# Every 512 KB row transfer of a fused attention and FFN kernel is cut into two halves of 64 partitions

## The chip, the cores and the metric

The kernel runs on the 8 cores of one Trainium2 chip. Each core has TensorE (matmul), VectorE (DVE), ScalarE (ACT), GpSimd (POOL) and SyncE (SP), which here issues all the transfers; the 16 DMA engines of a core carry them. The metric is the device time in microseconds of the slowest core.

## The reference, cut to what matters

```python
def attn(x, Wr, Wk, Wv, Wo, decay, ln_w):       # x: (4, 4096, 1024)
    r = sigmoid(x @ Wr.T); k = x @ Wk.T; v = x @ Wv.T
    log_decay = log(clip(sigmoid(decay), 1e-7))
    scale = exp(t * log_decay)
    cum = cumsum(k * v / clip(scale, 1e-10), axis=time)
    y = rmsnorm(r * cum * scale, ln_w)
    return y @ Wo.T

def ffn(h, W, b, lora_down, lora_up, down_aux, up_aux):
    lilora = up_aux @ (lora_up @ (lora_down @ down_aux))
    return h @ W.T + b + h @ lilora.T

x = x + attn(layernorm(x), ...)
x = x + ffn(layernorm(x), ...)
```

## The kernel before

Each of the 4 sequences is given to two cores; a core owns 2048 rows of it (x_own) and also reads the first 2048 rows (x_pre), from which it computes the running sum that its own half starts with. The program is written as five instruction streams by hand. A wait is an instruction of its own in front of the one that needs it (L909), and VectorE and GpSimd also wait for their own previous instruction each time (L907). SP works its stream in order, so a transfer that waits holds up every one behind it.

Everything large comes in pieces of 128 rows of 1024 floats, 512 KB, with a row on each of the 128 partitions:

- Prologue, to about 103 us. `ln_chunk_p1` loads one of 16 chunks of x_pre into one of three buffers in turn (xt0, xt1, x1tc, which the profile calls xt and x1tc), takes its statistics on VectorE (L312, L314, L316), turns them into scale and bias on ScalarE (L323, L328) and VectorE (L333) and applies them on ScalarE (L347). `ln_chunk_p2` transposes the chunk on TensorE into psTb (L360) and copies it to lnT on ScalarE (L365). Between two chunks, `weight_round` is called twice, 24 times in all for Wk, Wv and Wr: load into wstage or k_m1 (shown as k_m; L237), cast to bf16 (L260), eight transposes into psTb (L266), copy out on ScalarE (L283). There is one psTb, so a round's transposes wait for the copy of the round before. Each stage buffer is loaded again once its cast is done.
- The small low-rank matrices follow, to about 156 us, through transfers that the change leaves alone (up_aux, down_aux).
- The prefix sum over x_pre (`prefix_iter`, to about 349 us) and the own half (`mid_iter`, two times eight steps, to about 709 us). The first eight chunks of x_own are brought in by `ln_chunk_p1` beside the second half of the prefix, the other eight beside the first half of the own part. Beside the last eight steps, `weight_round` brings in Wo and Wf; for Wf the low-rank product is computed on TensorE (L246) and added to the stage on VectorE (L252).
- The last part (`part3`), 16 row tiles, from about 709 us. Per tile: 16 matmuls with Wo (L650), the residual sum on VectorE with the x tile that was loaded one tile ahead (L694, load at L685), statistics (L699 to L707), ScalarE (L712 to L724), transposes (L586), 16 matmuls with Wf (L604), two VectorE steps (L619, L625) and the store from one of three output buffers (L630). At its start stand eight small transfers into invcols (L545) and one of 512 KB into b_bcast (L563), which are left alone.

Each such transfer adds 16 to a semaphore of its buffer: x0, x1, x2 for the three x buffers, w0 and w1 for the two stages, st0 to st2 for the three output buffers.

Of the kernel before, what the change touches and what calls it, by code (L numbers as in the profile page):

```python
# [31 lines left out]
def build_nc(debug=False):  # L32
    nc = bass.Bass("TRN2", target_bir_lowering=False)
# [21 lines left out]
    with contextlib.ExitStack() as _stk:  # L55
# [21 lines left out]
        xtp = x1tc  # L77
# [38 lines left out]
        st0 = _stk.enter_context(nc.semaphore("st0"))  # L116
        st1 = _stk.enter_context(nc.semaphore("st1"))
        st2 = _stk.enter_context(nc.semaphore("st2"))
        block = _stk.enter_context(nc.Block())
        p = Prog()  # L120
        SEM = {"ld": s_ld, "st": s_st, "mm": s_mm, "ve": s_ve, "sc": s_sc,
               "gp": s_gp, "x0": s_x0, "x1": s_x1, "x2": s_x2,
               "w0": s_w0, "w1": s_w1,
               "st0": st0, "st1": st1, "st2": st2}

        def c(name):
            return p.counts.get(SEM[name], 0)

        def E(eng, semname=None, waits=(), inc_n=1):
            def run(fn):  # L130
                p.emit(eng, fn,
                       waits=[(SEM[s], v) for (s, v) in waits],
                       inc=(SEM[semname] if semname else None), inc_n=inc_n)
            return run
# [29 lines left out]
        @E("sync", "ld", inc_n=16)  # L164
        def _(e): return e.dma_start(out=small[:, 8:16], in_=decay8_h)
# [63 lines left out]
        def weight_round(src_h, slot, rc, stage, cbuf,  # L229
                         scale_lnw=False, m3_ps=None, m3_w=(), out_ve=None,  # L230
                         dma_w=()):
            sid, cid = id(stage), id(cbuf)
            ws = "w0" if stage is wstage else "w1"
            @E("sync", ws, inc_n=16,
               waits=[("ve", wstate["cast"].get(sid, 0))] + list(dma_w))
            def _(e, rc=rc, stage=stage):
                return e.dma_start(out=stage[:],  # L237
                                   in_=src_h[rc * 128:(rc + 1) * 128, :])
            ldv = c(ws)
            if m3_ps is not None:  # L240
                for j in range(2):
                    @E("tensor", "mm",
                       waits=(([(ws, ldv), ("sc", c("sc"))] + list(m3_w))
                              if j == 0 else ()))
                    def _(e, rc=rc, j=j, m3_ps=m3_ps):
                        return e.matmul(m3_ps[:, j * 512:(j + 1) * 512],  # L246
                                        uaT[:, rc * 128:(rc + 1) * 128],
                                        m2[:, j * 512:(j + 1) * 512],
                                        start=True, stop=True)
                @E("vector", "ve", waits=[("mm", c("mm")), (ws, ldv)])  # L250
                def _(e, stage=stage, m3_ps=m3_ps):
                    return e.tensor_add(stage[:], stage[:], m3_ps[:])  # L252
                if out_ve is not None:
                    out_ve.append(c("ve"))
                cast_w = [("ve", c("ve")), ("mm", wstate["tp"].get(cid, 0))]
            else:
                cast_w = [(ws, ldv), ("mm", wstate["tp"].get(cid, 0))]
            @E("vector", "ve", waits=cast_w)
            def _(e, stage=stage, cbuf=cbuf):
                return e.tensor_copy(cbuf[:], stage[:])  # L260
            wstate["cast"][sid] = vecast = c("ve")
            for kc in range(8):
                @E("tensor", "mm",
                   waits=([("ve", vecast), ("sc", psTbg["sc"])] if kc == 0 else ()))
                def _(e, kc=kc, cbuf=cbuf):
                    return e.transpose(psTb[:, kc * 128:(kc + 1) * 128],  # L266
                                       cbuf[:, kc * 128:(kc + 1) * 128],
                                       ident_t[:])
            wstate["tp"][cid] = mmt = c("mm")
            if scale_lnw:  # L270
                for kc in range(8):
                    @E("scalar", "sc", waits=([("mm", mmt)] if kc == 0 else ()))
                    def _(e, kc=kc, rc=rc, slot=slot):
                        return e.activation(  # L274
                            out=slot[:, kc * 1024 + rc * 128:
                                     kc * 1024 + (rc + 1) * 128],
                            in_=psTb[:, kc * 128:(kc + 1) * 128],
                            func=AF.Copy, scale=small[:, 56 + kc:57 + kc])
            else:
                slot3 = slot.rearrange("p (kc e) -> p kc e", kc=8)  # L280
                @E("scalar", "sc", waits=[("mm", mmt)])
                def _(e, rc=rc, slot3=slot3):
                    return e.copy(out=slot3[:, :, rc * 128:(rc + 1) * 128],  # L283
                                  in_=psTb3[:])
            psTbg["sc"] = c("sc")
            return c("sc")
# [8 lines left out]
        def ln_chunk_p1(src_h, i, tag="", use_castbuf=False, apply_ve=False):  # L295
            par = i % 2
# [6 lines left out]
            else:  # L303
                lnc = yA[:, 1024:2048] if par == 0 else yA[:, 2048:3072]
            xs = ("x0", "x1", "x2")[slot]
            @E("sync", xs, inc_n=16,
               waits=[last_applyx[slot], ("ve", last_bnx[slot])])
            def _(e, i=i, xt=xt):
                return e.dma_start(out=xt[:], in_=src_h[i * 128:(i + 1) * 128, :])
            ldx = c(xs)  # L310
            @E("vector", "ve", waits=[(xs, ldx), ("sc", last_ln[par])])
            def _(e, xt=xt): return e.bn_stats(bn0[:, 0:6], xt[:, 0:512])  # L312
            @E("vector", "ve")
            def _(e, xt=xt): return e.bn_stats(bn0[:, 6:12], xt[:, 512:1024])  # L314
# [246 lines left out]
        def part3(sc_swap, ld_he1, gp_all):  # L561
# [7 lines left out]
            last_stt = {0: 0, 1: 0}  # L569
            st_l1 = {"l1": 0, "oa": 0}  # L570
            oring = [k_m, u_m, csbuf]
            oring_st = [0, 0, 0]
            oabuf = [rbuf, k_m1]
            last_sttx = {0: 0, 1: 0}
            ld_pre = {}
# [35 lines left out]
            def stageC(ctx):  # L611
                ig, par = ctx["ig"], ctx["par"]
                x1t, oa, cols = ctx["x1t"], ctx["oa"], ctx["cols"]
                ot = oring[ig % 3]
                @E("vector", "ve", waits=[("mm", ctx["mm_ffn"]),
                                          ("sc", ctx["sc_inv"]),
                                          ("gp", gp_all)])
                def _(e, x1t=x1t, oa=oa, cols=cols):
                    return e.scalar_tensor_tensor(oa[:], psV[:], cols[:, 1:2],  # L619
                                                  x1t[:], ALU.mult, ALU.add)  # L620
                st_l1["oa"] = c("ve")
                @E("vector", "ve", waits=[("st" + str(ig % 3), oring_st[ig % 3]),
                                          ("ld", ld_b), ("gp", gp_all)])
                def _(e, ot=ot, oa=oa):
                    return e.tensor_add(ot[:], oa[:], b_bcast[:])  # L625
                last_x1[par] = ve_out = c("ve")
                sts = "st" + str(ig % 3)
                @E("sync", sts, inc_n=16, waits=[("ve", ve_out)])
                def _(e, ig=ig, ot=ot):
                    return e.dma_start(out=out_h[ig * 128:(ig + 1) * 128, :],  # L630
                                       in_=ot[:])
                oring_st[ig % 3] = c(sts)

            wo_mm = {}

# [22 lines left out]
            for h in range(2):  # L658
                for i in range(8):
# [15 lines left out]
                    for igp in ([ig, ig + 1] if ig == 0 else [ig + 1]):  # L675
                        if igp > 15:
                            continue
                        parp = igp % 8 % 2
                        xtp = xt0 if parp == 0 else xt1
                        xsp = "x0" if parp == 0 else "x1"  # L680
                        @E("sync", xsp, inc_n=16,
                           waits=[("ve", last_sttx[parp]),
                                  ("sc", sc_swap)])
                        def _(e, igp=igp, xtp=xtp):
                            return e.dma_start(  # L685
                                out=xtp[:],
                                in_=x_own[igp * 128:(igp + 1) * 128, :])
                        ld_pre[igp] = (xsp, c(xsp))
                    ld_x = ld_pre[ig]
                    @E("vector", "ve",  # L690
                       waits=[("mm", mm_wo), (ld_x[0], ld_x[1]),
                              ("ld", ld_he1), last_apply_r[ig % 3]])
                    def _(e, h=h, i=i, xt=xt, x1t=x1t, psWo=psWo):
                        return e.scalar_tensor_tensor(  # L694
                            x1t[:], psWo[:], invcols[:, 16 * h + i:16 * h + i + 1],
                            xt[:], ALU.mult, ALU.add)
# [193 lines left out]
        part3(sc_swap, ld_he1, c("gp"))  # L890
        dbg("invcols", invcols[:])

        for s in ("st0", "st1", "st2"):
            fv = c(s)
            @E("sync", waits=[])
            def _(e, s=s, fv=fv): return e.wait_ge(SEM[s], fv)
# [77 lines left out]
```

How the kernel before makes its waits and increments, by code:

```python
        def dbg(name, ap):  # L136
            if not debug:
                return
            t = nc.dram_tensor("dbg_" + name, list(ap.shape), ap.dtype,
                               kind="ExternalOutput").ap()
            w = [(SEM[s], p.counts.get(SEM[s], 0)) for s in
                 ("mm", "ve", "sc", "gp")]
            p.emit("sync", (lambda e, t=t, ap=ap: e.dma_start(out=t, in_=ap)),
                   waits=w, inc=SEM["ld"], inc_n=16)
            ldv = c("ld")
            for engn in ("sync", "tensor", "vector", "scalar", "gpsimd"):
                p.emit(engn, (lambda e, v=ldv: e.wait_ge(s_ld, v)))
# [747 lines left out]
            @E("sync", waits=[])  # L895
            def _(e, s=s, fv=fv): return e.wait_ge(SEM[s], fv)
# [6 lines left out]
            def body(eng):  # L903
                done = 0
                for fn, waits, inc, inc_n in p.streams[key]:
                    if own is not None and done > 0:
                        eng.wait_ge(own, done)
                    for (sem, v) in waits:
                        eng.wait_ge(sem, v)
                    ins = fn(eng)
                    if inc is not None:
                        ins.then_inc(inc, inc_n)
                        if inc is own:
                            done += inc_n
```

## Time and profile before

| | |
|---|---|
| median of 3 runs | 855.99 us (855.18 to 888.37) |
| the profiled execution's own time | 855.82 us |
| its span (slowest core, first to last instruction) | 854.3 us |
| spans of the 8 cores | 848.7 to 854.3 us |
| busy: TensorE, VectorE, ScalarE, GpSimd | 61%, 42%, 39%, 9% |
| DMA packets and bytes | 19520, 56.27 MB, mean 66 GB/s |

Busy shares are means over stages that differ: read which wait ends last in a stage. The profiled execution agrees with the median of the runs, so its durations can be used against it directly.

### The profile page before, as it was taken

What the parts mean: (1) busy time and instruction counts of PE and PEld (TensorE: products, weight loads), DVE (VectorE), ACT (ScalarE), POOL (GpSimd) and SP (SyncE); (2) the same over time, 40 slices, a digit from 0 to 9 for tenths busy, and PEclk for the clock granted to TensorE, in tenths of its full rate; (3) what the DMA queues carried; (4) which work ended last, traced back from release to release, by engine and by line L of the source; (5) the groups of instructions that cost most, each with busy time, mean ns of one, the idle gap of its engine ahead of it and who ended that gap; (6) DMA issues with size and microseconds to landing.
All of it is one profiled execution on the core that took longest, in us unless ns stands there. A gap on an engine that the chain in (4) does not pass through costs nothing.

```text
span 854.3 us, 8691 instructions; the slowest of 8 cores (848.7 to 854.3 us)
## 1 busy us (share of the span) xinstructions
PE 520.2 (61%) x2517; PEld 247.6 (29%) x2558; DVE 359.5 (42%) x478; ACT 335.3 (39%) x452; POOL 77.7 (9%) x43
## 2 busy tenths in 40 slices
PE   0443420799444459642552985577777765998995
PEld 0322310343222224221221432233333322444442
DVE  2443420144332323335324463354445532576675
ACT  3666550333333334253354541444444422223322
POOL 1000000023310013201100111111111110000000
PEclk9999999999877669867876997789888867999998
DMA  5777710200011110010100000311111103243342
GB/s 134 227 208 199 195 29 15 85 1 0 1 49 50 49 50 1 1 49 3 47 25 1 1 0 1 99 50 49 50 50 49 51 0 99 99 148 118 130 142 81
DMA packets 19520, 56.27 MB, mean 66 GB/s; under 512 B 5934, under 2 KB 5934, under 8 KB 19474
## 3 DMA queue, kind: packets, MB, share of 16 engines
q1 hardware_dynamic: 19474, 55.73, 21.1%
q8 instruction: 21, 0.34, 0.2%
q14 instruction: 25, 0.20, 0.1%
HBM read 47.32 MB, written 8.39 MB: 65 GB/s over the span
## 4 chain that ended last, share of the span: by engine, by line
PE 44%; DVE 19%; ACT 17%; issue 9%; POOL 4%; DMA 4%; SPq 1%; DVEq 1%; ACTq 0%; POOLq 0%
PE psK L377 14%; PE psV L377 10%; PE psV L604 5%; PE psTb L266 4%; PE psK L650 3%; ACT lnT L365 3%; DVE u_m L488 2%; PE psTb L360 2%; POOL k_m L418 2%; POOL k_m L482 2%; DVE u_m L456 2%; ACT slotA L274 2%; ACT csbuf L476 2%; PE psR L650 2%; DMA wstage<-up_aux 2%
## 5 line engine op out<-in xcount | busy, mean ns | idle before, releaser
L377 PE MATMUL psK<-lnT,slotA 128*128 128x512 bf16 x490 | 144.3, 454 | 10.4 <-ACT lnT L365 6.5
L377 PE MATMUL psV<-lnT,slotB 128*128 128x512 bf16 x506 | 115.4, 379 | 3.5 <-DVE u_m L398 3.2
L377 PEld LDWEIGHTS psK<-lnT,slotA 128*128 128x128 bf16 x512 | 58.4, 116 | 90.3 <-issue 54.0
L360 PE MATMUL psTb<-ident_t,yA 128*128 128x128 bf16 x192 | 22.7, 291 | 76.6 <-ACT lnT L365 46.7
L377 PEld LDWEIGHTS psV<-lnT,slotB 128*128 128x128 bf16 x512 | 49.7, 98 | 64.8 <-issue 5.8
L418 POOL TENSOR_TENSOR k_m<-u_m,csbuf 128x1024 f32<-128x1024 f32 x16 | 37.6, 2351 | 306.5 <-ACT csbuf L414 306.5
L266 PE MATMUL psTb<-ident_t,castbuf 128*128 128x128 bf16 x224 | 25.5, 284 | 65.6 <-DVE castbuf L260 38.3
L482 POOL TENSOR_TENSOR k_m<-u_m,csbuf 128x1024 f32<-128x1024 f32 x16 | 37.5, 2341 | 301.2 <-ACT csbuf L476 301.2
L377 PE MATMUL psR<-lnT,slotC 128*128 128x512 bf16 x256 | 59.5, 387 | 4.1 <-ACT csbuf L501 4.1
L604 PE MATMUL psV<-slotB,lnT 128*128 128x512 bf16 x249 | 58.8, 386 | 3.4 <-DVE u_m L625 1.7
L456 DVE TENSOR_TENSOR u_m<-k_m,psV 128x1024 f32<-128x1024 f32 x16 | 19.5, 1222 | 85.6 <-ACT csbuf L466 55.2
L488 DVE TENSOR_TENSOR_SCAN u_m<-ones_t,small,k_m 128x1024 f32<-128x1024 bf16 x16 | 37.6, 2351 | 32.6 <-POOL k_m L482 30.7
L360 PE MATMUL psTb<-ident_t,castbuf 128*128 128x128 bf16 x64 | 6.5, 263 | 63.7 <-ACT lnT L365 48.1
L422 DVE TENSOR_REDUCE u_m<-k_m 128x1 f32<-128x1024 f32 x16 | 19.5, 1220 | 59.9 <-POOL k_m L418 59.9
L414 ACT ACTIVATE csbuf<-rbuf 128x1024 f32<-128x1024 f32 x16 | 16.9, 1057 | 68.3 <-DVE rbuf L410 68.3
L398 DVE TENSOR_TENSOR u_m<-k_m,psV 128x1024 f32<-128x1024 f32 x16 | 19.5, 1222 | 52.7 <-PE psTb L360 26.6
L266 PEld LDWEIGHTS psTb<-ident_t,castbuf 128*128 128x128 bf16 x224 | 19.5, 128 | 76.0 <-issue 76.0
L360 PEld LDWEIGHTS psTb<-ident_t,yA 128*128 128x128 bf16 x192 | 17.6, 130 | 82.3 <-issue 81.3
L377 PEld LDWEIGHTS psR<-lnT,slotC 128*128 128x128 bf16 x256 | 25.3, 99 | 36.2 <-issue 7.8
L604 PEld LDWEIGHTS psV<-slotB,lnT 128*128 128x128 bf16 x256 | 25.3, 99 | 34.0 <-issue 5.2
L283 ACT COPY slotB<-psTb 128x1024 bf16<-128x1024 bf16 x16 | 16.2, 1012 | 47.0 <-PE psTb L266 47.0
L365 ACT COPY lnT<-psTb 128x1024 bf16<-128x1024 bf16 x32 | 31.7, 991 | 1.2 <-PE psTb L360 1.2
(134 smaller groups left out, 706.1 us busy)
## 6 DMA issues: line engine op xcount, KB each, us to landing
xt<-x_own SPq DMA_DIRECT2D x27, 512.0 KB, 3.9
xt<-x_pre SPq DMA_DIRECT2D x11, 512.0 KB, 6.9
wstage<-Wo SPq DMA_DIRECT2D x8, 512.0 KB, 3.4
xt<-Wf SPq DMA_DIRECT2D x8, 512.0 KB, 3.5
out<-k_m SPq DMA_DIRECT2D x6, 512.0 KB, 2.9
x1tc<-x_pre SPq DMA_DIRECT2D x5, 512.0 KB, 6.8
x1tc<-x_own SPq DMA_DIRECT2D x5, 512.0 KB, 3.3
out<-u_m SPq DMA_DIRECT2D x5, 512.0 KB, 2.9
```

What stands on the lines that cost most here:

```text
L266: return e.transpose(psTb[:, kc * 128:(kc + 1) * 128], cbuf[:, kc * 128:(kc + 1) * 128], ident_t[:])
L360: return e.transpose(psTb[:, j * 128:(j + 1) * 128], lnc[:, j * 128:(j + 1) * 128], ident_t[:])
L365: return e.copy(out=lnT3[:, :, i * 128:(i + 1) * 128], in_=psTb3[:])
L377: return e.matmul(ps[:, j * 512:(j + 1) * 512], wtile(slot, kc, m), lnT_mt(kc, h * H + j * 512, 512), start=(kc == 0), stop=(kc == 7))
L398: def _(e, kB=kB, uB=uB): return e.tensor_mul(uB[:], kB[:], psV[:])
L418: return e.tensor_mul(kB[:], uB[:], cB[:])
L422: return e.tensor_reduce(uB[:, 0:1], kB[:], AX.X, ALU.add)
L456: def _(e, kB=kB, uB=uB): return e.tensor_mul(uB[:], kB[:], psV[:])
L482: return e.tensor_mul(kB[:], uB[:], cB[:])
L488: return e.tensor_tensor_scan(out=uB[:], data0=ones_t[:], data1=kB[:], initial=init, op0=ALU.mult, op1=ALU.add)
L604: return e.matmul(psV[:, j * 512:(j + 1) * 512], lnT_mt(m, h * H + i * 128, 128), wmov(slotB, m, j), start=(m == 0), stop=(m == 7))
L650: return e.matmul(psWo[:, j * 512:(j + 1) * 512], yA_mt(m, h * H + i * 128, 128), wmov(slotA, m, j), start=(m == 0), stop=(m == 7))
```

## The change

Each of the 104 transfers of 512 KB (40 weight rounds, 32 chunks, 16 x tiles and 16 output tiles of the last part) becomes two transfers of 64 partitions, 256 KB each, issued one after the other by SP with the same waits. The second has a semaphore of its own (x0b, x1b, x2b, w0b, w1b, st0b, st1b, st2b). Whoever waited for the first now waits for both. Nothing else is moved.

```diff
             @E("sync", ws, inc_n=16,
                waits=[("ve", wstate["cast"].get(sid, 0))] + list(dma_w))
             def _(e, rc=rc, stage=stage):
-                return e.dma_start(out=stage[:],
-                                   in_=src_h[rc * 128:(rc + 1) * 128, :])
+                return e.dma_start(out=stage[0:64, :],
+                                   in_=src_h[rc * 128:rc * 128 + 64, :])
+            @E("sync", ws + "b", inc_n=16,
+               waits=[("ve", wstate["cast"].get(sid, 0))] + list(dma_w))
+            def _(e, rc=rc, stage=stage):
+                return e.dma_start(out=stage[64:128, :],
+                                   in_=src_h[rc * 128 + 64:(rc + 1) * 128, :])
             ldv = c(ws)
+            ldvb = c(ws + "b")
...
-                       waits=(([(ws, ldv), ("sc", c("sc"))] + list(m3_w))
+                       waits=(([(ws, ldv), (ws + "b", ldvb), ("sc", c("sc"))]
+                               + list(m3_w))
...
-                @E("vector", "ve", waits=[("mm", c("mm")), (ws, ldv)])
+                @E("vector", "ve", waits=[("mm", c("mm")), (ws, ldv),
+                                          (ws + "b", ldvb)])
                 def _(e, stage=stage, m3_ps=m3_ps):
                     return e.tensor_add(stage[:], stage[:], m3_ps[:])
...
-                cast_w = [(ws, ldv), ("mm", wstate["tp"].get(cid, 0))]
+                cast_w = [(ws, ldv), (ws + "b", ldvb),
+                          ("mm", wstate["tp"].get(cid, 0))]
...
-            @E("vector", "ve", waits=[(xs, ldx), ("sc", last_ln[par])])
+            ldxb = c(xs + "b")
+            @E("vector", "ve", waits=[(xs, ldx), (xs + "b", ldxb),
+                                      ("sc", last_ln[par])])
             def _(e, xt=xt): return e.bn_stats(bn0[:, 0:6], xt[:, 0:512])
...
-                @E("vector", "ve", waits=[("st" + str(ig % 3), oring_st[ig % 3]),
+                sts = "st" + str(ig % 3)
+                @E("vector", "ve", waits=[(sts, oring_st[ig % 3][0]),
+                                          (sts + "b", oring_st[ig % 3][1]),
                                           ("ld", ld_b), ("gp", gp_all)])
...
                 @E("sync", sts, inc_n=16, waits=[("ve", ve_out)])
                 def _(e, ig=ig, ot=ot):
-                    return e.dma_start(out=out_h[ig * 128:(ig + 1) * 128, :],
-                                       in_=ot[:])
-                oring_st[ig % 3] = c(sts)
+                    return e.dma_start(out=out_h[ig * 128:ig * 128 + 64, :],
+                                       in_=ot[0:64, :])
+                @E("sync", sts + "b", inc_n=16, waits=[("ve", ve_out)])
+                def _(e, ig=ig, ot=ot):
+                    return e.dma_start(out=out_h[ig * 128 + 64:(ig + 1) * 128, :],
+                                       in_=ot[64:128, :])
+                oring_st[ig % 3] = (c(sts), c(sts + "b"))
...
                     @E("vector", "ve",
                        waits=[("mm", mm_wo), (ld_x[0], ld_x[1]),
+                              (ld_x[0] + "b", ld_x[2]),
                               ("ld", ld_he1), last_apply_r[ig % 3]])
```

The loads of `ln_chunk_p1` and of the x tiles in `part3` are cut in the same way.

## Rows read from the trace of the kernel before

**Rows 1.** The page, part 4: the chain that ended last, by engine

```profile
PE 44%; DVE 19%; ACT 17%; issue 9%; POOL 4%; DMA 4%; SPq 1%; DVEq 1%; ACTq 0%; POOLq 0%
```

**Rows 2.** Windows: start:end, length, busy us (instructions) by engine, TensorE clock, DMA, GB/s

```profile
24.80:100.40 75.60, 30.37 (x241) 23.25 (x242) 31.78 (x61) 45.57 (x60) 0.00 (x0) 1.00 0.75 215
...
709.00:854.00 145.00, 116.23 (x600) 54.50 (x610) 88.72 (x112) 42.56 (x67) 0.00 (x0) 0.94 0.35 120
```

**Rows 3.** The chain in the prologue: start us, us, what

```profile
24.81 1.02 PE psTb L266 x8
...
32.36 1.03 PE psTb L266 x8
```

**Rows 4.** Timeline of SP's queue in the prologue: start us, us, queue, line, transfer

```profile
30.94 0.33 SPq L237 DMA_DIRECT2D wstage<-Wk  x1
31.87 0.33 SPq L237 DMA_DIRECT2D k_m<-Wk  x1
32.35 0.33 SPq L309 DMA_DIRECT2D xt<-x_pre  x1
```

**Rows 5.** DMA issues from 24 to 101 us: count, KB, median us to landing

```profile
xt<-x_pre SPq DMA_DIRECT2D x8, 512.0 KB, 6.9
...
k_m<-Wv SPq DMA_DIRECT2D x4, 512.0 KB, 6.3
```

**Rows 6.** Timeline of VectorE in one prologue period; brackets: idle before, and releaser

```profile
45.29 0.69 DVE L260 CAST castbuf<-wstage 128x1024 bf16<-128x1024 f32 x1 [0.24 <-PE psTb L360]
46.26 0.69 DVE L260 CAST y2A<-k_m 128x1024 bf16<-128x1024 f32 x1 [0.28 <-DMA k_m<-Wv]
...
49.18 0.21 DVE L316 BATCH_NORM_AGGREGATE mvB<-bn 128x2 f32<-128x12 f32 x1 [0.17 <-DVE bn L314]
```

**Rows 7.** Timeline of TensorE in the same period

```profile
47.48 1.01 PE L266 MATMUL psTb<-ident_t,castbuf 128*128 128x128 bf16 x8 [2.02 <-ACT lnT L365]
49.74 1.01 PE L266 MATMUL psTb<-ident_t,y2A 128*128 128x128 bf16 x8 [1.25 <-ACT slotB L283]
```

**Rows 8.** Timeline of ScalarE in the same period

```profile
51.75 0.30 ACT L323 ACTIVATE colsB<-mvB,small 128x1 f32<-128x1 f32 x1
```

**Rows 9.** The chain in the last part, between L619 and L625

```profile
795.81 0.02 DVEq L909
795.83 0.05 issue
```

**Rows 10.** The chain at the chunks of x_own: first and last L312

```profile
235.48 0.70 DVE bn L312
...
457.06 0.70 DVE bn L312
```

**Rows 11.** The chain at the rounds of Wf: first and last L252

```profile
549.09 1.23 DVE xt L252
...
688.40 1.23 DVE xt L252
```

**Rows 12.** The chain in the last part: L694, L625

```profile
821.40 1.29 DVE x1t L694
...
849.97 1.22 DVE k_m L625
```

**Rows 13.** The chain at the start of the last part

```profile
707.15 2.05 DMA invcols<-x1t
...
709.70 5.39 DMA xt<-x_own
...
715.26 1.29 DVE x1t L694
```

**Rows 14.** Timeline of SP's queue: the last issue

```profile
851.28 0.33 SPq L630 DMA_DIRECT2D out<-k_m  x1
```

**Rows 15.** The page, part 6, DMA issues: count, KB, median us to landing

```profile
xt<-x_own SPq DMA_DIRECT2D x27, 512.0 KB, 3.9
...
out<-k_m SPq DMA_DIRECT2D x6, 512.0 KB, 2.9
```

More of the change, by code:

```diff
@@ L118, in build_nc @@
         st2 = _stk.enter_context(nc.semaphore("st2"))
+        s_x0b = _stk.enter_context(nc.semaphore("s_x0b"))
+        s_x1b = _stk.enter_context(nc.semaphore("s_x1b"))
+        s_x2b = _stk.enter_context(nc.semaphore("s_x2b"))
+        s_w0b = _stk.enter_context(nc.semaphore("s_w0b"))
+        s_w1b = _stk.enter_context(nc.semaphore("s_w1b"))
+        st0b = _stk.enter_context(nc.semaphore("st0b"))
+        st1b = _stk.enter_context(nc.semaphore("st1b"))
+        st2b = _stk.enter_context(nc.semaphore("st2b"))
         block = _stk.enter_context(nc.Block())
@@ L123, in build_nc @@
                "w0": s_w0, "w1": s_w1,
-               "st0": st0, "st1": st1, "st2": st2}
+               "st0": st0, "st1": st1, "st2": st2,
+               "x0b": s_x0b, "x1b": s_x1b, "x2b": s_x2b,
+               "w0b": s_w0b, "w1b": s_w1b,
+               "st0b": st0b, "st1b": st1b, "st2b": st2b}
         def c(name):
@@ L308, in _ @@
             def _(e, i=i, xt=xt):
-                return e.dma_start(out=xt[:], in_=src_h[i * 128:(i + 1) * 128, :])
+                return e.dma_start(out=xt[0:64, :],
+                                   in_=src_h[i * 128:i * 128 + 64, :])
+            @E("sync", xs + "b", inc_n=16,
+               waits=[last_applyx[slot], ("ve", last_bnx[slot])])
+            def _(e, i=i, xt=xt):
+                return e.dma_start(out=xt[64:128, :],
+                                   in_=src_h[i * 128 + 64:(i + 1) * 128, :])
             ldx = c(xs)
-            @E("vector", "ve", waits=[(xs, ldx), ("sc", last_ln[par])])
+            ldxb = c(xs + "b")
+            @E("vector", "ve", waits=[(xs, ldx), (xs + "b", ldxb),
+                                      ("sc", last_ln[par])])
             def _(e, xt=xt): return e.bn_stats(bn0[:, 0:6], xt[:, 0:512])
@@ L571, in part3 @@
             oring = [k_m, u_m, csbuf]
-            oring_st = [0, 0, 0]
+            oring_st = [(0, 0), (0, 0), (0, 0)]
             oabuf = [rbuf, k_m1]
@@ L626, in stageC @@
                 last_x1[par] = ve_out = c("ve")
-                sts = "st" + str(ig % 3)
                 @E("sync", sts, inc_n=16, waits=[("ve", ve_out)])
                 def _(e, ig=ig, ot=ot):
-                    return e.dma_start(out=out_h[ig * 128:(ig + 1) * 128, :],
-                                       in_=ot[:])
-                oring_st[ig % 3] = c(sts)
+                    return e.dma_start(out=out_h[ig * 128:ig * 128 + 64, :],
[5 more added lines that the diff above has]
+                oring_st[ig % 3] = (c(sts), c(sts + "b"))
             wo_mm = {}
@@ L685, in _ @@
                             return e.dma_start(
-                                out=xtp[:],
-                                in_=x_own[igp * 128:(igp + 1) * 128, :])
-                        ld_pre[igp] = (xsp, c(xsp))
+                                out=xtp[0:64, :],
+                                in_=x_own[igp * 128:igp * 128 + 64, :])
+                        @E("sync", xsp + "b", inc_n=16,
+                           waits=[("ve", last_sttx[parp]),
+                                  ("sc", sc_swap)])
+                        def _(e, igp=igp, xtp=xtp):
+                            return e.dma_start(
+                                out=xtp[64:128, :],
+                                in_=x_own[igp * 128 + 64:(igp + 1) * 128, :])
+                        ld_pre[igp] = (xsp, c(xsp), c(xsp + "b"))
                     ld_x = ld_pre[ig]
@@ L891, in build_nc @@
         dbg("invcols", invcols[:])
-        for s in ("st0", "st1", "st2"):
+        for s in ("st0", "st1", "st2", "st0b", "st1b", "st2b"):
             fv = c(s)
```

## The prediction

> **What bounds the kernel now.** I read the chain that ended last first, then the stages by time window, and then the queue that issues the transfers, because only transfers and the waits on them are touched. The chain gives 44% of the span to TensorE, 19% to VectorE, 17% to ScalarE and 4% to DMA [rows 1]. So transfers set almost nothing directly. The windows add where they are dense: between 24.8 and 100.4 us the DMA engines are 0.75 busy, and from 709 us on 0.35 [rows 2]. In that first window the chain alternates between TensorE transposes into psTb and the ScalarE copies out of it. The same step stands at 24.81 and at 32.36 us [rows 3], so one period is 7.55 us and the window holds 10. Each period carries three loads of 512 KB, two of weights and one of x, which SP issues in some 1.5 us [rows 4].
>
> How close those loads come to the chain is what has to be read. The cast of wstage starts at 45.29 us, the cast of k_m at 46.26, and the last statistics step of the x chunk at 49.18 [rows 6]; each lasts 0.69, 0.69 and 0.21 us. TensorE takes the two casts at 47.48 and 49.74 us [rows 7], and ScalarE takes the statistics at 51.75 [rows 8]. The slack is 1.5 us for wstage (47.48 less 45.98), 2.8 us for k_m (49.74 less 46.95) and 2.4 us for x (51.75 less 49.39). The cast of k_m already waits 0.28 us for its landing (the bracket in rows 6), which costs nothing while the slack is there.
>
> **The change part by part.** It cuts 104 transfers of 512 KB into halves of 64 partitions: 40 weight loads, 32 chunk loads, 16 x loads and 16 stores of the last part. Bytes, addresses and the order on SP stay. Added are 104 issues on SP, and one more semaphore wait wherever such a transfer is waited for.
>
> The waits on VectorE. VectorE's sequencer takes its waits one after another behind the instruction before, and each costs 0.02 us for itself and 0.05 until the next, 0.07 us together, though the semaphore had long been reached [rows 9]. Added are 32 before L312, 32 before the casts of L260, 8 before L252, 16 before L694 and 13 before L625 (the first three stores of the ring need none), 101 in all or 7.1 us of VectorE time. What counts is where the chain runs through them:
> - In the first 110 us only one L312 and one cast at the very start are on the chain; afterwards the slack of 1.5 us and more covers 0.07 three times a period. 0.14 us.
> - Each of the eight pairs of own chunks is on the chain with one L312, the first at 235.48 and the last at 457.06 us [rows 10]. 8 x 0.07 = 0.56 us.
> - All eight L252, from 549.09 to 688.40 us, stand on the chain right behind TensorE's L246 [rows 11], since the wait for TensorE comes first in the list and the wait for the load after it. 8 x 0.07 = 0.56 us. The casts of Wo beside them are not on the chain: nothing, and were they, another 0.56.
> - In the last part the chain holds five L694, the first at 715.26 and the last at 821.40, and four L625, to 849.97 us [rows 12, 13]: 9 x 0.07 = 0.63. There TensorE is busy 116.23 of 145 us [rows 2] and hides the others; if it hid none the price were 29 x 0.07 = 2.0. VectorE is nearly as loaded (88.72 us of work and the gaps of its waits), so some iterations will tip over: I take the middle, 1.3 us.
> - TensorE gets eight added waits in front of L246, ahead of the wait for ScalarE that ends last: nothing. If that cover went, a few hundredths of a us each.
>
> The issues on SP. Two issues in a row stand 0.48 us apart (31.87 and 32.35) [rows 4], so the second half of a transfer is issued about 0.48 us after the first. Within a period of 7.55 us three more issues need 1.4 us of SP, which after its three issues is idle until the next stage is free. Behind each waiting issue on SP stands only the next transfer of the same program order. The k_m load shifts by 0.5 us and the x load by about 1.4 us (three second halves lie ahead of its end or are its own). Both are below the slack of 2.8 and 2.4 us. So I cost the steady prologue at nothing; the cover is that slack, and the rival below prices its loss.
>
> The landing of a half. No transfer of 64 whole rows is in the trace. A half moves half the bytes and shares the fixed part: 0.5 KB took 2.05 us to land and a 512 KB store takes 2.9 [rows 13, 15], so 512 KB cost about 0.9 us over the fixed part. From below, the pair lands when the whole did (0); a gain below zero is excluded except by hundredths, since both halves are waited for and the last byte leaves no sooner. From above, the second half lands 0.48 us later and the data part doubles, 0.48 + 0.9 = 1.4 us. The place nearest to the row is a pair whose second half only starts later, so I take 0.5. It matters twice. At the start of the last part VectorE stands waiting for the x load issued at 709.70, 5.39 us on the chain [rows 13]; there the queue is filled by the 512 KB of b_bcast just ahead, so part of the delay hides, but not the added wait: 0.5 us, range 0 to 1.4. And the last store, issued at 851.28 [rows 14], ends the kernel: 0.5 us, range 0 to 1.4. Elsewhere an x load of this part is issued a tile ahead, 145 / 16 = 9 us, and lands within 3.9 us [rows 15].
>
> Sum: 0.14 + 0.56 + 0.56 + 1.3 + 0.5 + 0.5 = 3.6 us. The profiled execution took 855.82 us (span 854.3), the median of the three runs is 855.99, so the two agree and the sum gives 859.4; I say 859.5. With both ends of every bound the case runs from 857 to 862.
>
> A rule of the Trainium skill speaks against the change: "DMA: Bandwidth & Descriptors", section "Rules for kernel authors", says not to bother with two transfers to disjoint partition halves, as they serialize on the same 16 engines. By it alone the halves would simply take the place of the whole, which is the sum as it stands. "SBUF — State Buffer", section "Door 1: The DMA port swizzle", goes further: 64 partitions reach only 8 of 16 ports, 196 GB/s at 1 MiB instead of 328. No transfer here shows it; an estimate from that page would be 1.57 MB per period at 196 GB/s, 8.0 us, thus 4.6 us more over ten periods, 864. This is the page behind the first rival.
>
> **The rivals.** First, slower: the prologue becomes paced by its loads. Its DMA engines are 0.75 busy [rows 2], so if a half-height transfer costs over 1.33 times as much engine time per byte, 7.55 us no longer hold three loads. The k_m stage is also a closed loop: landing 6.3 us after issue [rows 5], cast 0.69, next issue, about 7.1 of 7.55 us. Beyond the slack of 2.4 to 2.8 us every further us per period is paid ten times. At a factor of 1.5 the period is 7.55 x 0.75 x 1.5 = 8.5, so +9.4 us; at 2 it is 11.3, +38. Part of the busy share is waiting for first packets, which need not grow, so I set the case near the lower end: 3.6 + 0.9 (store and first x load) + 9.4 = 870, reaching from 864 to 898. For it speaks the x load, which already lands 6.9 us after its issue [rows 5] where a store takes 2.9; against it, that the bytes and engines are the same.
>
> Second, nothing: TensorE hides the added waits of the last part and the ScalarE steps behind it absorb the others, and both landings stay within the shadow of what is ahead. Then 856.
>
> Third, slightly faster: the halves land independently and the first bytes of each are moved sooner, so the start of the last part shortens. At most a part of its 5.39 us, say 2 us: 854. Against it, each reader waits for both.
>
> **How the numbers follow.** Forecast 0.58; paced prologue 0.20, of which 0.09 lies over 2% (above 873, from a factor of about 1.55); nothing 0.15; faster 0.07, nearly all within 2%. A measurement of this kernel can tell about 2% from no change. So faster 0.02, same 0.89, slower 0.09. The range takes in the forecast, the second case and the lower half of the paced one: 855 to 869. The cores' spans differ by up to 5.6 us among themselves (848.7 to 854.3), one more reason not to go narrower.
>
> **What would show it.** Right: the chain before L694 and L625 shows one more 0.02 + 0.05 pair each; the transposes of the prologue still come every 7.55 us; the last store's second half is issued about 0.48 us after its first and the span ends about 0.5 us later than that step did. Wrong: in the prologue VectorE waits for a landing by more than 2 us and ScalarE or TensorE then wait for a cast, the DMA share near 1; or transfers of the last part that land more than 1.4 us later; or SP with issues over 0.48 us apart.

## The result, and the profile after

Eight runs of each kernel, in one comparison: before 856.06 us median, after 865.81 us. Some executions of either kernel are several per cent longer because the cores of one die run at a lower clock; every ratio here leaves those out. The ratio is 1.0112, with a 95% interval of 1.0099 to 1.0125, so the change costs 9.7 us (8.5 to 10.7). The profiled execution after took 868.07 us, that of a second profile of the same kernel 864.97. The forecast was 3.5 us slower: the sign held and the time lies inside the stated range, but the cost is almost three times the forecast one.

Page after, its head and the chain by engine, which answers to [rows 1]:

```profile
span 866.2 us, 9064 instructions; the slowest of 8 cores (857.7 to 866.2 us)
...
PE 42%; DVE 19%; ACT 16%; issue 10%; DMA 5%; POOL 4%; SPq 1%; DVEq 1%; ACTq 0%; POOLq 0%
```

DMA and "issue" have one point more each. No engine took over. The windows (columns as in [rows 2]; prologue and last part):

```profile
24.80:100.40 75.60, 30.03 (x239) 23.15 (x240) 30.74 (x59) 43.94 (x59) 0.00 (x0) 1.00 0.92 210
...
709.00:866.00 157.00, 124.05 (x629) 57.48 (x640) 88.70 (x112) 43.14 (x68) 0.00 (x0) 0.92 0.43 111
```

These are the slowest cores, 0 before and 6 after. The DMA engines are 0.92 busy in the prologue instead of 0.75, at nearly the same rate (210 GB/s, before 215), a factor of 1.23 in busy share. Over all eight cores the share is 0.67 to 0.76 before and 0.90 to 0.96 after, with means of 0.71 and 0.93, a factor of 1.30. So halves of 64 neighbouring partitions keep the engines busy for about 1.2 to 1.3 times as long, and the prediction's threshold of 1.33 was core 0's; from the mean share it is 1.40. The factor stays below either, and the period did not grow. The chain in the prologue, against [rows 3]:

```profile
64.95 1.03 PE psTb L286 x8
...
72.51 1.03 PE psTb L286 x8
...
80.07 1.03 PE psTb L286 x8
```

The period is 7.56 us. SP's queue, against [rows 4] and [rows 14]:

```profile
33.37 0.47 SPq L248 DMA_DIRECT2D wstage<-Wk  x1
33.93 0.54 SPq L253 DMA_DIRECT2D wstage<-Wk  x1
34.56 0.55 SPq L248 DMA_DIRECT2D k_m<-Wk  x1
...
862.14 0.47 SPq L659 DMA_DIRECT2D out<-k_m  x1
862.70 0.55 SPq L663 DMA_DIRECT2D out<-k_m  x1
```

An issue of half a transfer takes longer than that of a whole: 0.47 to 0.55 us against 0.33, and the next one follows after 0.56 to 0.63 us instead of 0.48. What VectorE meets in one period of the prologue, against [rows 6]:

```profile
47.71 0.69 DVE L280 CAST castbuf<-wstage 128x1024 bf16<-128x1024 f32 x1 [0.31 <-PE psTb L388]
48.71 0.69 DVE L280 CAST y2A<-k_m 128x1024 bf16<-128x1024 f32 x1 [0.31 <-DVE castbuf L280]
50.20 0.69 DVE L340 BATCH_NORM_STATS2 bn<-x1tc 128x6 f32<-128x512 f32 x1 [0.80 <-DMA x1tc<-x_pre]
```

VectorE now waits 0.80 us for an x chunk, well inside the slack that rows 7 and 8 gave it. The chain before L655 (L625 before) shows the added waits: four L950 in a row, one of them new, 0.02 us and 0.05 to the next.

```profile
860.57 0.02 DVEq L950
860.59 0.05 issue
860.64 0.02 DVEq L950
860.66 0.05 issue
...
860.84 1.23 DVE k_m L655
```

Where the time comes from is read by laying the same VectorE instructions of two executions side by side. The table is worked out from the VectorE timelines of all cores: the start of a step less the start of the core's first VectorE step, the median of that over the eight cores, and this kernel's median less that of the kernel before, in us. The first column is when the step starts in the kernel before, from the start of the span.

| start, us | after | after, 2nd profile | whole transfers, doubled waits | halves, one semaphore | only the ends halved |
|---|---|---|---|---|---|
| 30 | +0.6 | +0.9 | +0.2 | +0.6 | 0.0 |
| 105 | +0.7 | +0.9 | +0.2 | +0.6 | 0.0 |
| 348 | +2.3 | +1.9 | +1.7 | +0.2 | +0.1 |
| 432 | +3.0 | +2.6 | +2.1 | 0.0 | 0.0 |
| 496 | +5.4 | +4.9 | +4.5 | +0.1 | 0.0 |
| 685, last L252 | +6.5 | +6.0 | +5.5 | +0.2 | +0.2 |
| 712, first L694 | +7.7 | +7.4 | +5.4 | +1.9 | +1.3 |
| 726, first L619 | +8.7 | +8.3 | +5.4 | +2.7 | +2.4 |
| 826, a late L694 | +9.9 | +9.5 | +6.6 | +2.7 | +2.4 |
| 847, last L625 | +8.9 | +8.5 | +5.6 | +2.8 | +2.4 |

The last three columns are experiments below. The eight cores of one profile lie up to 5 us apart in a row, and two profiles of kernels that don't differ in a stretch part there by up to 1.7 us (a kernel that is the one before up to 709 us showed -1.7 at 432), so a single row carries that much; the steps from 432 to 496 and from 685 to 726 stand in both profiles of the changed kernel. The last store adds: from the start of the last L625 to the span's end it was 854.3 - 849.97 = 4.3 us, and is now 866.2 - 860.84 = 5.4 (medians over the cores 4.3 and 5.4).

**The start of the last part.** The chain after, against [rows 13]:

```profile
714.63 2.04 DMA invcols<-x1t
...
717.18 0.51 SPq L718
...
717.77 6.77 DMA xt<-x_own
...
724.73 1.30 DVE x1t L735
```

From the start of the invcols transfer to the first residual step it was 8.11 us on this chain before, and is 10.10 now; over the cores the medians are 8.26 and 9.90. Of these 1.6 us, 0.6 lies ahead of the x transfer on the chain (717.77 - 716.67 = 1.10 us after the invcols landing instead of 0.50: the second half waits for the first one's issue), and about 1.1 in its landing (medians 6.6 and 5.5 us).

**The stretch from 432 to 496 us.** The delay that is added here is on TensorE: with the same work, the granted clock is lower. The windows of core 0, before and then after (the number behind the engines is the granted clock):

```profile
420.00:500.00 80.00, 46.53 (x214) 21.65 (x219) 36.13 (x43) 37.07 (x40) 7.85 (x4) 0.81 0.02 7
```

```profile
420.00:500.00 80.00, 46.97 (x206) 21.26 (x211) 34.69 (x41) 36.04 (x40) 7.03 (x3) 0.79 0.03 7
```

On all eight cores it is 0.81 to 0.82 before and 0.79 after. TensorE's timeline on core 0 shows the place, before and then after:

```profile
434.69 1.01 PE L360 MATMUL psTb<-ident_t,castbuf 128*128 128x128 bf16 x8 [15.93 <-ACT lnT L365]
435.93 4.16 PE L377 MATMUL psK<-lnT,slotA 128*128 128x512 bf16 x15 [0.22 <-issue]
439.92 3.62 PE L377 MATMUL psV<-lnT,slotB 128*128 128x512 bf16 x16
...
464.88 5.03 PE L377 MATMUL psK<-lnT,slotA 128*128 128x512 bf16 x15 [0.22 <-issue]
469.75 3.62 PE L377 MATMUL psV<-lnT,slotB 128*128 128x512 bf16 x16
```

```profile
433.81 1.01 PE L388 MATMUL psTb<-ident_t,castbuf 128*128 128x128 bf16 x8 [16.00 <-ACT lnT L393]
435.05 5.66 PE L405 MATMUL psK<-lnT,slotA 128*128 128x512 bf16 x15 [0.22 <-issue]
440.54 3.62 PE L405 MATMUL psV<-lnT,slotB 128*128 128x512 bf16 x16
...
465.56 5.76 PE L405 MATMUL psK<-lnT,slotA 128*128 128x512 bf16 x15 [0.22 <-issue]
471.16 3.62 PE L405 MATMUL psV<-lnT,slotB 128*128 128x512 bf16 x16
```

After 16 us of idleness TensorE starts at half rate (1.2 of 2.4 GHz). The 16 matmuls into psK take 3.99 us from their start to that of psV before, and 5.49 after; the next 16 take 3.5 us in both. So the stretch at half rate reaches further into the same work, 1.5 us at this place. At the next chunk the same 16 matmuls take 4.87 us before and 5.60 after, 0.7 us more.

Read on every core, this is no matter of scatter. In the kernel before, each of the eight cores has one of these two groups short: the first at 4.0 to 4.4 us on five cores, with the second at 4.9 to 5.3, or the second at 4.4 on the other three, with the first at 6.0. In both profiles of the changed kernel both groups are long on all eight cores, 5.5 to 6.0 us.

### The profile page after: what moved, and what is told of

Read it like the earlier page. It is cut to its first block, busy times and chain, and to the rows that moved or that the text cites. A ratio compares the mean times of both kernels' runs of the same rounds, so it can differ in the third digit from the quotient of the medians.

```text
span 866.2 us, 9064 instructions; the slowest of 8 cores (857.7 to 866.2 us)
## 1 busy us (share of the span) xinstructions
PE 522.4 (60%) x2517; PEld 247.8 (29%) x2558; DVE 359.4 (41%) x478; ACT 335.8 (39%) x452; POOL 77.8 (9%) x43
## 4 chain that ended last, share of the span: by engine, by line
PE 42%; DVE 19%; ACT 16%; issue 10%; DMA 5%; POOL 4%; SPq 1%; DVEq 1%; ACTq 0%; POOLq 0%
PE psK L405 13%; PE psV L405 10%; PE psV L632 4%; PE psTb L286 4%; PE psR L683 3%; POOL k_m L446 2%; ACT lnT L393 2%; PE psTb L388 2%; DVE u_m L516 2%; PE psK L683 2%; ACT slotA L294 2%; DVE u_m L484 2%; POOL k_m L510 2%; DVE u_m L426 2%; ACT csbuf L504 2%
## 5 line engine op out<-in xcount | busy, mean ns | idle before, releaser
L480 ACT COPY k_m<-psK 128x1024 f32<-128x1024 f32 x16 | 16.2, 1011 | 41.5 <-PE psK L405 39.2
```

## The experiments

Each ratio is against the kernel before as it ran in the same comparison, with its 95% interval; 0.1% is 0.86 us.

**Waits and transfers apart.** The first kernel leaves the transfers whole and only waits twice on the same semaphore; the second halves the transfers, both halves count on one semaphore, and each reader waits once, for the sum.

```diff
-            @E("vector", "ve", waits=[(xs, ldx), ("sc", last_ln[par])])
+            @E("vector", "ve", waits=[(xs, ldx), (xs, ldx),
+                                      ("sc", last_ln[par])])
...
```

> Whole transfers as in the kernel before, but every wait for a load or an output buffer that the change doubles is there twice, on the same semaphore. If the added waits cost what the sum said (0.07 us each where the chain runs through them), this is 2 to 3 us over the kernel before, near 858.5, and the prologue, the start of the last part and its end stay as before. If the waits carry most of the 9.7 us, 862 or more. If they are hidden, 856.

Measured 860.27 us, 1.0051 (1.0036 to 1.0066): +4.4 us, against about 2.5 expected.

```diff
-            @E("sync", xs + "b", inc_n=16,
+            @E("sync", xs, inc_n=16,
...
-            @E("vector", "ve", waits=[(xs, ldx), (xs + "b", ldxb),
-                                      ("sc", last_ln[par])])
+            @E("vector", "ve", waits=[(xs, ldx), ("sc", last_ln[par])])
...
```

> The halves as in the changed kernel, but both count on the buffer's one semaphore and their reader waits once for the sum: all the transfers, none of the added waits. If the two causes add up, this is the changed kernel less what the waits cost, 863. If the transfers are nothing, 856 to 857; if they are all of it, 865.

Measured 858.81 us, 1.0033 (1.0021 to 1.0045): +2.8 us. The window 24.80:100.40 reads, on core 0:

```profile
24.80:100.40 75.60, 30.23 (x240) 23.07 (x238) 32.06 (x61) 45.42 (x60) 0.00 (x0) 1.00 0.93 209
```

So the load on the DMA engines is that of the changed kernel, and the period bears it. The two parts give 0.51 + 0.33 = 0.84%, of 1.12% (0.96% when repeated). These times are the slowest core's. The span of the median core, averaged over the timed runs behind the ratios, rises by 4.2 us with the waits, by 3.9 with the halves and by 8.7 in the changed kernel as repeated below, so there the parts come within 0.6 us of the whole. The delay between 432 and 496 us comes with the waits (+2.4 in the table) and not with the halves (+0.1); the clock of that window is 0.79 on all cores in the first kernel, 0.81 to 0.82 in the second.

**Another cut.** As the changed kernel, with both semaphores, but cut by columns: 128 partitions of 512 floats each.

```diff
-                return e.dma_start(out=xt[0:64, :],
-                                   in_=src_h[i * 128:i * 128 + 64, :])
+                return e.dma_start(out=xt[:, 0:512],
+                                   in_=src_h[i * 128:(i + 1) * 128, 0:512])
...
```

> As the changed kernel, same number of transfers, issues, semaphores and waits, but cut by columns: all 128 partitions, 512 columns each, so rows of 2 KB. If 64 partitions are what makes a half slow (DMA share 0.92 against 0.75 in the prologue), the share goes back to 0.75 to 0.80, the x load at the start of the last part to 5.5 us from 6.8, and the time to 861 to 863. If the number of transfers and issues is what costs, the time stays at 865 to 866 and the share stays above 0.85.

Measured 861.34 us, 1.0064 (1.0051 to 1.0078). The window and SP's queue on core 0:

```profile
24.80:100.40 75.60, 30.38 (x242) 23.24 (x241) 31.97 (x61) 45.57 (x60) 0.00 (x0) 1.00 0.75 214
```

```profile
30.85 0.33 SPq L248 DMA_DIRECT2D wstage<-Wk  x1
31.28 0.38 SPq L253 DMA_DIRECT2D wstage<-Wk  x1
```

With all 128 partitions in each half the DMA share is 0.75 again (0.71 to 0.80 over the cores) and an issue takes 0.33 to 0.38 us. What is left, 5.5 us, is near what the waits cost alone.

**The exposed ends whole.** As the changed kernel, but the first two x loads of the last part and the last store are not cut.

```diff
+                            n = 128 if igp < 2 else 64
...
+                        if igp >= 2:
+                            @E("sync", xsp + "b", inc_n=16,
...
```

> As the changed kernel, but the first two x loads of the last part and the very last store are whole. If the start and the end of the last part cost what the traces show (1.4 and 1.0 us in the median core), this is 2.4 us less than the changed kernel, 863.4. If the time lost there comes back elsewhere, 865 to 866.

Measured 861.64 us, 1.0064 (1.0047 to 1.008): 4.2 us less than the changed kernel of the first comparison, 3.3 less than its repetition (4.1 and 2.7 by the ratios), where 2.4 had been expected.

**The changed kernel again**, on another chip, to have its size and its profile twice.

> The changed kernel itself once more, beside the others of this set, since the whole-ends kernel came out 4.2 us below it where 2.4 us were due. If the first comparison holds, ratio 1.011 (865.8). If part of it belonged to that occasion, 1.007 to 1.009 (862 to 864).

Measured 864.97 us, 1.0096 (1.0078 to 1.0114). The jump between 432 and 496 us is there again.

**Which waits.** One kernel doubles the wait only before L312 (32 waits), one all the others.

```diff
-            @E("vector", "ve", waits=[(xs, ldx), ("sc", last_ln[par])])
+            @E("vector", "ve", waits=[(xs, ldx), (xs, ldx),
+                                      ("sc", last_ln[par])])
```

> The kernel before with the doubled wait in front of the chunk statistics L312 alone, 32 waits. By the sum 0.6 us. The waits-only kernel lost 2.5 us at once between its steps at 432 and 496 us, where the half-rate stretch of TensorE's clock lasted longer; if the small delays ahead of it cause that, this kernel shows the jump and costs 3 to 3.6 us, 859.5. If the jump comes from elsewhere, 0.6 to 1.1 us, 857.

Measured 856.38 us, 1.0009 (0.999 to 1.0027).

> The kernel before with the doubled waits everywhere but in front of L312: casts, L252, L694, L625. By the sum 0.56 + 1.3 = 1.9 us, 858.2. The chain up to 430 us holds none of them, so by the clock theory there is no jump between 432 and 496 us. If the jump is there all the same, 860.5.

Measured 859.99 us, 1.0043 (1.0028 to 1.0058). They add up to 0.52%, the 0.51% of all waits. But the step does not sit where I had put it: in the second kernel it is +2.3 from 432 to 496 us and the clock of the window 0.79 on six cores, though nothing on the chain ahead of 430 us has an added wait but the very first cast; in the first it is only +0.9. By cores, both groups of matmuls are long on seven of eight in the second kernel and on two of eight in the first. The theory that the delays of the chunk steps ahead push TensorE into the longer stretch falls in that form.

**The waits of the last part alone** (29 before L694 and L625).

```diff
+                                          ("st" + str(ig % 3), oring_st[ig % 3]),
...
+                              (ld_x[0], ld_x[1]),
```

> The kernel before with the doubled waits in the last part alone, in front of L694 and L625, 29 waits. Up to 709 us every stream does the same work as before. By the sum 1.3 us, and the waits-only kernel lost 1.2 us in that stretch: 857.5, with no jump between 432 and 496 us. If the longer half-rate stretch there is no consequence of delays ahead of it, the jump appears here too: 859.5.

Measured 856.51 us, 1.0003 (0.9991 to 1.0015). Its profile is 1.2 us longer from 726 to 826 us, and 0.3 from 726 us to the last L625; the timed runs give 0.3, at most 1.3. No jump at 432 us.

**The number of transfers.** Column halves that count on one semaphore: 104 more transfers, no added wait.

```diff
-                return e.dma_start(out=xt[:], in_=src_h[i * 128:(i + 1) * 128, :])
+                return e.dma_start(out=xt[:, 0:512],
+                                   in_=src_h[i * 128:(i + 1) * 128, 0:512])
+            @E("sync", xs, inc_n=16,
+               waits=[last_applyx[slot], ("ve", last_bnx[slot])])
+            def _(e, i=i, xt=xt):
+                return e.dma_start(out=xt[:, 512:1024],
+                                   in_=src_h[i * 128:(i + 1) * 128, 512:1024])
...
```

> Cut by columns (128 partitions, 512 columns) and one semaphore per buffer: the number of transfers alone, with neither half the partitions nor added waits. If the transfers' 2.8 us come from the 64 partitions, 856 to 857; if from the number of transfers and issues, 858.5 to 859.

Measured 857.74 us, 1.0007 (0.9997 to 1.0016). By the upper end of the interval the number of transfers costs less than 1.4 us. With the waits (0.51%) it gives 0.58%, beside the 0.64% of the column cut with two semaphores. (In its profile the first x load took 7.0 to 8.4 us to land on three cores, and 5.1 to 6.0 on the others; the timed runs show no such cost, and it wasn't followed up.)

**Which partitions.** Halves of 64 rows of 4 KB again, on one semaphore, but the even partitions and then the odd ones.

```diff
-                return e.dma_start(out=xt[:], in_=src_h[i * 128:(i + 1) * 128, :])
+                return e.dma_start(out=xt[0:128:2, :],
+                                   in_=src_h[i * 128:(i + 1) * 128:2, :])
...
```

> One semaphore per buffer and transfers of 64 rows of 4 KB again, but the even partitions in one and the odd ones in the other, so that each transfer spans the whole height. If 64 contiguous partitions are slow because of where they lie, the DMA share in the prologue falls from 0.93 towards 0.75 and the time to 856 to 857. If a transfer of 64 rows is slow as such, share 0.93 and 858.8.

Measured 857.52 us, 1.0027 (1.0001 to 1.0053), the medians 0.6 us apart: too wide to place it between the column cut and the halves of neighbours. Its profile is not: window and SP's queue on core 0, and the page's DMA issues.

```profile
24.80:100.40 75.60, 30.37 (x240) 23.23 (x240) 32.68 (x63) 45.58 (x61) 0.00 (x0) 1.00 0.72 214
```

```profile
29.58 0.47 SPq L248 DMA_DIRECT2D wstage<-Wk  x1
30.15 0.54 SPq L253 DMA_DIRECT2D wstage<-Wk  x1
```

```profile
out<-k_m SPq DMA_DIRECT2D x12, 256.0 KB, 2.4
```

The same rows of 4 KB and the same count of partitions, and the DMA share is 0.72, not 0.93. Over the cores it is 0.67 to 0.83, with a mean of 0.77: a little above the 0.71 of the kernel before, well below the 0.88 to 0.94 of the neighbouring halves on one semaphore. A store lands in 2.4 us. In the changed kernel it is

```profile
out<-k_m SPq DMA_DIRECT2D x12, 256.0 KB, 3.2
```

The first x load of the last part, with its second half, lands in 5.0 us in the median core with alternate partitions and in 5.4 by columns, against 5.5 whole and 6.6 as neighbouring halves. So what makes the landing of a half slow is that its 64 partitions are neighbours, while the longer issue on SP (0.47 to 0.54 us) goes with their number. (Either other cut also takes its rows from DRAM at a stride; but the whole transfer reads neighbouring rows there and is fast, so neighbours in DRAM are not what is slow.) This is what the Trainium skill states in "SBUF — State Buffer", section "Door 1: The DMA port swizzle": a transfer to a contiguous block of 64 partitions reaches half of the 16 ports. The trace agrees in the direction. The 1.67 between its two bandwidths (328 and 196 GB/s) was no measure of this kernel, whose DMA engines showed 1.23 to 1.30.

**Only the exposed ends halved.** The kernel before, with nothing cut but the first two x loads of the last part and the last store, into neighbouring halves on one semaphore.

```diff
+                    n = 64 if ig == 15 else 128
...
+                            n = 64 if igp < 2 else 128
...
```

> The kernel before with only the first two x loads of the last part and the very last store in halves of 64 partitions, on the same semaphores, no wait added. By the traces 2.4 us at the start of the last part and 1.0 us at the end: 859.4. By the sum of the forecast 1.0: 857. The prologue and the middle stay as before.

Measured 859.55 us, 1.0034 (1.0022 to 1.0046): +2.9 us from three transfers, as much as the 2.8 from all 104, with intervals of about 1 us on each. In the median core it is 2.7 of 3.9 us, and the table shows where the rest can lie: the start of the kernel, +0.6 with all halved and 0.0 here. Its TensorE timeline at the start of the last part, core 1, and below it the kernel before, core 0:

```profile
720.61 1.01 PE L586 MATMUL psTb<-ident_t,castbuf 128*128 128x128 bf16 x8 [12.18 <-ACT castbuf L727]
721.42 5.98 PE L656 MATMUL psK<-slotA,yA 128*128 128x512 bf16 x16
727.23 3.62 PE L604 MATMUL psV<-slotB,lnT 128*128 128x512 bf16 x16
```

```profile
720.36 1.01 PE L586 MATMUL psTb<-ident_t,castbuf 128*128 128x128 bf16 x8 [10.51 <-ACT castbuf L712]
721.16 5.11 PE L650 MATMUL psK<-slotA,yA 128*128 128x512 bf16 x15
726.11 3.62 PE L604 MATMUL psV<-slotB,lnT 128*128 128x512 bf16 x16
```

The later x tile also leaves TensorE idle for longer (12.18 us, not 10.51; medians over the cores 12.2 and 10.6), and the first matmuls after it take 5.81 us to the start of psV instead of 4.95 (medians 5.8 and 4.9). From the first L694 to the first L619 the median over the cores is 15.6 us here, 15.4 and 15.5 in the changed kernel and in its one-semaphore form, and 14.5 to 14.9 in the nine kernels, the one before among them, that leave this load on the chain and don't cut it into neighbouring partitions.

**A version that beats both.** The exposed load is worth moving. The kernel before, with the first two x loads of the last part issued ahead of the invcols transfers, whose results they don't need.

```diff
-            ld_pre = {}
+            ld_pre = ld_first
...
-                    for igp in ([ig, ig + 1] if ig == 0 else [ig + 1]):
+                    for igp in ([] if ig == 0 else [ig + 1]):
...
+        for igp, (xtq, xsq) in enumerate(((xt0, "x0"), (xt1, "x1"))):
+            @E("sync", xsq, inc_n=16, waits=[("sc", sc_swap)])
+            def _(e, igp=igp, xtq=xtq):
+                return e.dma_start(out=xtq[:],
+                                   in_=x_own[igp * 128:(igp + 1) * 128, :])
```

> Whole transfers, single waits, but the first two x loads of the last part are issued ahead of the eight transfers into invcols instead of behind b_bcast. The first L694 then waits for invcols alone, 6 us earlier: 5 us faster than the kernel before, 851. If TensorE or the clock takes it back, 853 to 855; if nothing hangs on that wait, 856.

Measured 850.17 us, 0.9931 (0.9916 to 0.9947): 5.9 us faster than before, 14.8 faster than the changed kernel as repeated. Its chain goes from the invcols landing straight to the residual step:

```profile
704.24 2.03 DMA invcols<-x1t
...
706.38 1.29 DVE x1t L694
```

## Why the prediction came out as it did

**The steps that failed.** Every place at which the sum expected a cost did cost something, but the sum priced an added wait and a later landing by their own length alone. Four of its terms came out too small, and what TensorE's clock does behind a delay stood in none. For the transfers, 0.5 + 0.5 us stood where halves without added waits time at 2.8; for the waits, 2.6 us where doubled waits without halves time at 4.4. The terms follow one by one, measured in the table.

**Held.** The steady prologue at nothing: 30 to 105 us adds 0.1 us or less, the slack of [rows 6 to 8] took the later landings. The price of one wait, 0.02 + 0.05 us, and its place in the chain. The stretch of the L252 waits: +1.1 us from 496 to 685 (+1.0 in the second profile and with doubled waits), where 0.56 stood, and 1.12 if the casts of Wo counted.

**Rival 1, the paced prologue,** hung on a factor of 1.33 in engine time per byte. The factor is 1.23 on the slowest cores and 1.30 over all. The share went to 0.92, so it was not far off, and that the prologue had just enough room is partly luck: no row of the kernel before gave the factor. The rival "nothing" fell with the intervals of both halves of the change; the rival "faster" with the landing of the first x load, 1.1 us later and not 2 sooner.

**Failed: "0.5 us" for the first x load of the last part.** It cost 2.2, and 2.3 with only the ends halved (685 to 726 us). The working had taken "a pair whose second half only starts later" as the nearest row and let b_bcast ahead hide part. Nothing was hidden, and three things add up: 0.6 us on SP, 1.1 us in the landing, since 64 neighbouring partitions land later, and 0.7 to 0.9 us of TensorE at half rate after the longer idleness, which stood in no term. (Together 2.4 to 2.6, against 2.2 and 2.3 in the rows, within their scatter.) The first two are 1.6 us over the cores, a little over the upper bound of 1.4: "0.48 us" per issue on SP was a whole transfer's; a half's is 0.56 to 0.63. That was one of the signs of being wrong that the prediction gave ("SP with issues over 0.48 us apart").

**Failed: "0.5 us" for the last store.** It is 1.1 us, inside the 0 to 1.4 given, but not at the value taken.

**Failed: "0.14 us" for the start of the kernel.** Up to 30 us it is +0.6 and +0.9 in the two profiles, and +0.6 with the halves on one semaphore too, but +0.2 by columns: it is the halves' landing while nothing covers it yet. On the slowest core the chain now waits there for the third x chunk, as it did not before:

```profile
20.85 8.40 DMA x1tc<-x_pre
```

The sum had only two waits there, because the slack was read from the steady period alone.

**Failed: the waits up to 496 us, 0.56 us for eight L312.** The timed total of all waits is 4.4 us where 2.6 was forecast. From 105 to 432 us the two profiles of the changed kernel and the one with nothing but waits doubled show +1.7 to +2.3 each, where about 0.5 stood (the scatter of 1.7 us applies, and doubling only L312 timed at 0.8). From 432 to 496 they show another +2.4, where TensorE runs at half rate for longer. No term had this, since the sum let a wait cost its own length only. What tips that stretch is open. Both groups of matmuls there are long on all eight cores in the five profiles of kernels with all the waits added (the changed kernel twice, all waits doubled, columns with two semaphores, ends whole), on seven cores with all but L312 doubled, on two with only L312 doubled, and on no core of the seven others, the kernel before and the one with only the last part's waits among them. That it goes with added waits ahead of 430 us is shown; which of them, and by what path, is not.

**Too large: the waits of the last part, 1.3 us.** They run up as forecast to 826 us, +1.2 in the changed kernel, but 1.0 of it is gone again at the last L625; from 726 us to there it is +0.2 in both profiles of the changed kernel and in that of the doubled waits, and the kernel with those waits alone timed at +0.3. Where the last tile gives it back was not traced.

**The sum.** As measured the changed kernel's terms are 0.7 (to 105 us), 2.3 (to 432), 2.4 (to 496), 1.1 (to 685), 2.2 (start of the last part), 0.2 (to the last L625) and 1.1 (last store), 10.0 us, against 9.7 timed; with the scatter of single rows, so close an agreement is partly luck. The two separate kernels give 4.4 + 2.8 = 7.2. The 2.5 us between that and 9.7 (1.0 against the repetition) is mostly a matter of which core is slowest: in the median core it is 4.2 + 3.9 = 8.1 against 8.7. The rest was not traced to a place.

## What to carry to other kernels

Look first for the few transfers on which an engine stands waiting with nothing beside it: here three of 104 carried most of the transfers' cost, and moving two of them ahead of unrelated work gave 5.9 us. If a transfer must be cut, cut it so that each piece keeps all partitions, and let the pieces of one buffer count on one semaphore, with the reader waiting for their sum; that cut timed at no measurable cost (1.0007). Pieces of every second partition kept the DMA share low, but their time was not pinned down (1.0001 to 1.0053). Where the added delay falls on an engine that has just been idle, price what TensorE's clock does next to it, not only the wait's own 0.07 us.

## What the runs showed of the hardware

- A DMA issue on SP mostly takes 0.47 to 0.55 us for 64 partitions, neighbours or every second one, and 0.33 to 0.38 for 128, whether 256 or 512 KB (e.g. 0.33 whole, 0.33 and 0.38 by columns).
- Halves of 64 neighbouring partitions raised the DMA share in the prologue from 0.67 to 0.76 (over the cores) to 0.88 to 0.96 for the same bytes; even and odd partitions gave 0.67 to 0.83, column halves 0.71 to 0.80 (0.78 to 0.84 with one semaphore).
- 1.7 us more of idleness ahead of TensorE (12.18 against 10.51) went with 16 matmuls that took 5.81 instead of 4.95 us behind it; at 435 us the same 16 matmuls took 5.5 instead of 4.0 us with the idleness ahead almost unchanged (16.00 against 15.93 us), so idleness just ahead is not the whole of it.
- A wait on a semaphore that has long been reached took 0.02 us and 0.05 to the next in VectorE's stream, and 101 of them there, with eight on TensorE, cost the kernel 4.4 us.
